# A mixture-of-experts stage whose first image is projected expert by expert

## The edit

The first image's 80 steps run with the expert outside and the tile inside, so each expert's weights serve five steps in a row. All its sums go into `qkv`; the second accumulator `qkv_odd`, and GpSimd's addition of the two, are left to the other images. Two low halves move behind the routing, and the second image's rows are loaded ahead of the sixth expert's weights instead of behind the last. Since the staging buffers lie in `ex_t`, which now holds weights for longer, ScalarE waits for all low halves before it first writes there.

```diff
             def run(b, s, attend, project, ahead):
                 for p, pieces in enumerate(PIECES):
-                    if project:
+                    if project and b + 1 == 0:
+                        expert(0, 0, p % NT, p // NT)
+                    elif project:
                         expert(b + 1, 1 - s, *divmod(p, E))
...
+            def load_normed(b):
+                sp.wait_ge(ssq_done, NT * b)
+                sp.wait_ge(xf_turned, NC * b)
+                sp.dma_start(h_ln[:], scratch["h2"][b]).then_inc(hl_loaded, 16)
+
             for e in range(E):
                 n = e % STAGES
+                if e == STAGES + 2:
+                    load_normed(1)
...
-            step(-2, True, False)
             step(-1, True, False)
...
-                if e == E - 1:
+                if b == 0 and e == E - 1:
+                    pool.wait_ge(q_acc, NT * e + t + 1)
+                    pool.sem_inc(qkv_done, 1)
+                elif e == E - 1:
...
                 if kind == "turn_ex":
+                    if b == 0 and n == 0:
+                        act.wait_ge(o_low, E)
...
-                n = NT * E * b + E * t + e
-                acc = qkv_odd[:, t % 2] if e % 2 else qkv[:, s, t]
+                n = NT * e + t if b == 0 else NT * E * b + E * t + e
+                acc = qkv_odd[:, t % 2] if e % 2 and b else qkv[:, s, t]
...
-                if e < 2:
+                if e == 0 or (e == 1 and b):
...
-                    dve.wait_ge(q_acc, n - 1)
+                    dve.wait_ge(q_acc, n - 1 if b else n - NT + 1)
...
-                    if kind == "route" and n in (1, 2):
-                        low_halves(n)
...
                 if kind == "route":
                     router(b, s, n)
+                    if b == 0 and n == ROUTE_PARTS - 1:
+                        low_halves(1)
+                        low_halves(2)
...
-                n = E * t + e
+                n = E * t + e if b else NT * e + t
```

More of the change, by code:

```diff
@@ L1134, in step @@
                 if load_ln:
[L1135 to L1138, removed]
+                    load_normed(b + 3)
+                if b >= 0:
                     sp.wait_ge(y_out, NT * (b + 1))
@@ L1270, in expert @@
                         dve.wait_ge(qkv_done, NT * b)
-                    elif t >= 2:
+                    elif t >= 2 and b:
                         dve.wait_ge(qkv_done, NT * b + t - 1)
                 dve.wait_ge(q_done, n + 1)
-                src = q_bank[:, (E * t + e) % 3, 0:W3]
-                if e < 2:
+                src = q_bank[:, (n - NT * E * b) % 3, 0:W3]
+                if e == 0 or (e == 1 and b):
                     nc.vector.tensor_scalar(acc, src, w[:, s, t, e:e + 1], None, ALU.mult).then_inc(q_acc, 1)
                 else:
-                    dve.wait_ge(q_acc, n - 1)
+                    dve.wait_ge(q_acc, n - 1 if b else n - NT + 1)
                     nc.vector.scalar_tensor_tensor(out=acc, in0=src, scalar=w[:, s, t, e:e + 1], in1=acc,
```

## The computation

```python
h = einsum('bhid,oi,od->bho', x, weighted_sum, weight)        # 16 images, 512 tokens, 256 channels
h = concatenate([h, txt], axis=1)                             # 640 tokens an image
h = h + attention(layernorm(h))
h = h + ffn(layernorm(h))

def ffn(x):                                                   # E = 16 experts, H = 128
    w = softmax over the experts that the router leaves in     # n x 16
    q, k, v = [einsum('ne,neh->nh', w, einsum('nc,ech->neh', x, p)) for p in (q_proj, k_proj, v_proj)]
    o = softmax(q @ k.T / sqrt(H)) @ v
    return einsum('enh,ehc->nc', einsum('ne,nh->enh', w, o), o_proj)
```

## Baseline

| what | value |
|---|---|
| profiled execution, own time | 3770.07 us |
| its span | 3768.3 us |
| PE (TensorE matmul) busy | 3524.8 us, 94% of the span |
| PEld (TensorE weight load) busy | 2939.1 us, 78% |
| DVE (VectorE) busy | 2879.0 us, 76% |
| ACT (ScalarE) busy | 975.3 us, 26% |
| POOL (GpSimd) busy | 731.7 us, 19% |
| first load of the expert stage issued | 1582.71 us |
| load of the last expert's weights used by ScalarE | 1644.47 us |

### Its profile

One profiled execution on the slowest core, in us unless ns is written; L12 is line 12 of the kernel. 1 busy time (PEld: TensorE's weight loads), 2 busy tenths in 40 slices (PEclk: granted clock), 3 DMA queues, 4 the chain that ended last, 5 costly groups with the idle time before them and its releaser, 6 DMA issues.

```text
span 3768.3 us, 66141 instructions
## 1 busy us (share of the span) xinstructions
PE 3524.8 (94%) x24532; PEld 2939.1 (78%) x24532; DVE 2879.0 (76%) x6401; ACT 975.3 (26%) x1442; POOL 731.7 (19%) x908
## 2 busy tenths in 40 slices
PE   6888849999999999689999999999999999999997
PEld 6888824555555555379999999999999999999995
DVE  7677668888888888266777877788778777777875
ACT  2444405555555555411001101100110110011001
POOL 2434432323232323220000000000000000000000
PEclk9999959999999999789999999999999999999998
DMA  5555353344334342130000000000000000000000
GB/s 189 188 199 197 142 151 83 98 98 97 99 94 102 94 102 70 40 94 1 22 8 15 22 22 8 15 22 8 22 15 22 8 15 22 8 22 15 15 1 21
DMA packets 99448, 232.02 MB, mean 62 GB/s; under 512 B 13329, under 2 KB 53905, under 8 KB 99153
## 3 DMA queue, kind: packets, MB, share of 16 engines
q1 hardware_dynamic: 99152, 228.00, 20.7%
HBM read 153.59 MB, written 74.38 MB: 60 GB/s over the span
## 4 chain that ended last, share of the span: by engine, by line
PE 53%; DVE 3%; issue 1%; DMA 1%; ACT 0%; POOL 0%; POOLq 0%; DVEq 0%; SPq 0%
PE c_q_ps L1455 11%; PE c_q_ps L1457 11%; PE c_q_ps L1456 11%; PE c_y_ps L1506 4%; PE c_y_ps L1507 3%; PE c_y_ps L1508 3%; PE c_y_ps L1490 2%; PE c_y_ps L1485 1%; DVE c_h_res L1429 1%; PE c_x_ps L1475 1%; PE c_x_ps L1476 1%; PE c_x_ps L1477 1%; PE c_x_ps L1528 1%; PE c_x_ps L1527 1%; PE c_x_ps L1517 1%
## 5 line engine op out<-in xcount | busy, mean ns | idle before, releaser
L1455 PE MATMUL c_q_ps<-c_p_hi,c_xt_hi 128*128 128x384 f32 x2560 | 891.1, 348 | 18.7 <-DVE c_qkv_odd L1279 7.9
L1457 PE MATMUL c_q_ps<-c_p_hi,c_xt_lo 128*128 128x384 f32 x2560 | 871.0, 340 | 0.0
L1456 PE MATMUL c_q_ps<-c_p_lo,c_xt_hi 128*128 128x384 f32 x2560 | 868.0, 339 | 0.0
L713 DVE TENSOR_REDUCE b_neg_max<-b_mx_ps 128x1 f32<-128x512 f32 (+3 forms) x1536 | 684.8, 483 | 113.0 <-PE b_mx_ps L814 78.5
L680 ACT ACTIVATE b_ex<-b_st_ps 128x1024 f32<-128x1024 f32 (+1 forms) x512 | 496.6, 971 | 453.6 <-PE b_st_ps L834 443.0
L1455 PEld LDWEIGHTS c_q_ps<-c_p_hi,c_xt_hi 128*128 128x128 f32 x2560 | 486.5, 190 | 57.2 <-DVE c_p_lo L1259 17.2
L811 PE MATMUL b_mx_ps<-b_ks,b_qs 96*128 96x512 bf16 (+3 forms) x1536 | 427.7, 317 | 87.5 <-DVE b_consts_bf L706 29.8
L1456 PEld LDWEIGHTS c_q_ps<-c_p_lo,c_xt_hi 128*128 128x128 f32 x2560 | 486.9, 190 | 25.2
L1457 PEld LDWEIGHTS c_q_ps<-c_p_hi,c_xt_lo 128*128 128x128 f32 x2560 | 486.2, 190 | 0.0
L1279 DVE SCALAR_TENSOR_TENSOR c_qkv_odd<-c_q_ps,c_w,c_qkv_odd 128x384 f32<-128x384 f32 x560 | 345.2, 616 | 103.2 <-PE c_q_ps L1457 88.1
L1279 DVE SCALAR_TENSOR_TENSOR c_qkv<-c_q_ps,c_w,c_qkv 128x384 f32<-128x384 f32 x560 | 345.2, 617 | 98.3 <-PE c_q_ps L1457 95.2
(11 more groups left out here) (181 smaller groups left out, 5571.3 us busy)
## 6 DMA issues: line engine op xcount, KB each, us to landing
a_x_in<-x_t SPq DMA_DIRECT2D x16, 2048.0 KB, 9.7
s_pieces<-a_pieces SPq DMA_DIRECT2D x16, 1920.0 KB, 7.5
b_qs<-s_pieces SPq DMA_DIRECT2D x64, 240.0 KB
b_ks<-s_pieces SPq DMA_DIRECT2D x64, 240.0 KB
s_h<-a_h SPq DMA_DIRECT2D x16, 640.0 KB, 10.6
s_v<-a_v_out SPq DMA_DIRECT2D x16, 640.0 KB, 3.4
b_qs<-s_pieces SPq DMA_DIRECT2D x64, 160.0 KB
b_ks<-s_pieces SPq DMA_DIRECT2D x64, 160.0 KB
```

What stands on the lines that cost most here:

```text
L713: last = nc.vector.tensor_reduce(neg_max[:, g % 2, j, to:to + 1], mx_bank[:, unit % 2, col:col + k1 - k0], AX.X, ALU.max, negate=True)
L1455: nc.tensor.matmul(dst, xt_hi[:, s, c, rows], p_hi[:, c, e], start=(c == 0), stop=False)
L1456: nc.tensor.matmul(dst, xt_hi[:, s, c, rows], p_lo[:, c, e], start=False, stop=False)
L1457: last = nc.tensor.matmul(dst, xt_lo[:, s, c, rows], p_hi[:, c, e], start=False, stop=(c == NC - 1))
```

## A guess before measuring

The prediction took TensorE to bound the expert stage except in its opening, where experts' arrival does; 15 us gained over 14 steps, less 1 us of stalls, gave 3754 us, 3747 to 3760 in 8 of 10 cases.

## Measured

Run time stayed within half a per cent, down by 0.37%.

The changed kernel takes 3754.57 us (median of 8 runs, 3746.76 to 3761.1) beside 3768.72 us of the kernel before (8 runs, 3763.6 to 3771.0): a ratio of 0.9963, 95% interval 0.9952 to 0.9974. That is 14.15 us, or 0.37%, less.

The account below looks back on a forecast made before the run.

Parts of the forecast that it names:

- an expert's way: Expert stage's opening: each of 16 experts arrives through load, rounding and split; TensorE's weight loads wait 17.2 us for low halves.
- the sum: Forecast reckoning from the first matmul after routing: 14 steps go from 32.1 us to about 17 us, 15 us gained.
- The 14 steps: Fourth to eighteenth step: 2.6 steps in 5 us of low clock, 11.4 in 11.9 us; about 17 instead of 32.1 us.
- The start: First accumulation after routing: hardly moves; routing ends two splits of 0.96 us earlier, but three splits now stand before it.
- What is given back: Second image's norm and routing: twelve splits, 11.5 us of VectorE, make it about 19.9 of 20 us busy; 1 us of stalls.
- Carried to the end: After the opening: second image's rows come early enough, and TensorE, full afterwards, carries the 15 us gain to the end.
- The additions that GpSimd no longer does: First image's additions of the two accumulators on GpSimd: claimed off the path; no size given.
- The way to the other side: VectorE overfills, TensorE's clock drops, 45 steps at 1.92 instead of 1.04 us: loses 40 us, 3793 us; slower 0.03.

## Looking back

### Why the prediction was right

**The main cause.** The kernel became 14.15 us faster because its first image no longer calls for a new expert's weights at every step (one tile by one expert, six matmuls), but at every fifth. In the old order 14 steps of the first tile's pass over the experts took 32.1 us, paced by the arrival of weights through three staging buffers; in the new one the same number of steps takes 17.2 us. That is 14.9 us, and the rest of the image gave none of it back. With the weights alone in the new order, and the sums, the accumulators and GpSimd's additions as before, the kernel took 3757.5 us: nearly all of the gain. And with ScalarE's rounding done five times over, the old order lost 19.9 us and the new one 3.8 us, so in the new order the weights' arrival is nearly hidden. One part of the change, the earlier load of the second image's rows, was not tried by itself; up to 2.6 us of the gain may belong to it, since in the old order these rows were loaded beside the last expert, whose load took 6.2 us instead of 3.6.

The prediction named load, rounding and split as an expert's way. The chain of work that ended last shows one link more: a buffer was loaded again only after GpSimd had taken the low half of the output weights (1.5 us of a turn of 6.3 us). That left the sum untouched, since it went from start to start of matmuls. Which link would have had to be shorter, or whether more buffers would have done the same, was not tried.

**The 14 steps.** The prediction worked from the pace of a step without waits (1.04 us at the full clock, 1.92 us at the half) and 5 us of half clock after the wait for routing, and came to about 17 us; measured were 17.2, with 5.6 us at the half clock. The 14.9 us gained fall into three parts, read from the starts of the matmuls. 9.3 us were waits that the profile names. About 2.7 us more went into stopping and starting again around them, 0.2 to 0.35 us at each of ten pauses. About 3 us were the clock: after pauses of 0.3 to 1.3 us from 1625 us on it fell at 1641 us and stayed low until 1651 us, so that some 22 matmuls took 0.32 instead of 0.17 us. Between 1640 and 1660 us the granted clock was 0.74 (a mean of the 1.2 and the 2.4 GHz level); in the changed kernel, without pauses, it was 1.00, which is 2.4 GHz. (Between 1620 and 1640 us it was 0.90 and 0.83: both begin at the low clock, behind the wait for routing.) The Trainium skill, "TensorE: Matmul & The Clock Gate", section "Loop structure matters more than you think", says that the loop nest decides whether matmuls stay warm, and shows a long wait for a transfer at every matmul as the nest that lets the clock drop. This trace agrees that the nest decides, with 0.74 against 1.00, and its pauses were short ones of at most 1.6 us.

**The start.** The prediction held that routing which ends two splits earlier does not move the first accumulation, since these splits and a third one still stand before it. Put back among the routing, the splits left the first accumulation at 35.36 us after the stage's first load, against 35.35 us, and the kernel at 3752.0 us. The move in the change has no part in the gain.

**What is given back.** The prediction allowed 1 us for stalls, since twelve splits of 0.96 us now lie among the second image's norm and routing, and put VectorE at 19.9 of 20 us in the fullest stretch. It was busy for 18.89 us there, and TensorE for 19.87. From the eighteenth step to the first image's end mark (the first transpose of its q and k) it took 75.4 us, against 76.8 us before. TensorE's waits in that stretch are small both times (0.8 us, 1.3 before), so no stalls were added. The clock, 0.98 for 20 us and 0.95 for 28 us before and 1.00 after, is worth about 1.8 us by estimate, enough for the difference; no run set it apart.

**Carried to the end.** From that transpose to the end of the span it is 2040.3 us before and 2040.9 us after: TensorE is nearly full there, and next to nothing is gained or lost. The additions that GpSimd no longer does were off the path, as forecast: with them back the gain stayed.

**The way to the other side** was that VectorE overfills, TensorE pauses and the clock falls for 45 steps. It did not come: VectorE still had 1.1 of 20 us free, and the clock stayed at 1.00. That the three PSUM banks helped to keep it away is likely, but no run had fewer.

**Luck in the number.** The forecast of 3754 us and the measured 3754.57 us lie closer together than the terms do. The changed kernel's runs spread from 3746.76 to 3761.1 us, and in the profiles the first image's stretch, from the stage's first load to that transpose, became 16.7 us shorter, where the forecast had 14; the earlier phases, which the change leaves alone, took 2.5 us longer in that execution.

### What to carry to other kernels

Where weights come in while they are first used, loop so that each arriving piece serves as many steps as its arrival takes time: one step of 1.04 us could not hide an arrival of 2.1 to 2.9 us, five could, and even 4.5 us nearly. Pauses of about 1 us between steps cost more than themselves, here about 2.7 us for stopping and starting again and about 3 us of lower clock on top of 9.3 us of waits. A wait that is put down to an accumulation may belong to a load that stands ahead of it in that engine's program; follow the chain before choosing what to speed up.

### What the hardware showed that was not expected

A matmul of 384 columns starts 320 ns after the one before it at the half clock (1.92 us for six) and 173 ns after it at the full clock (1.04 us for six): twice the clock made the steps 1.85 times as fast. The Trainium skill, "TensorE: Matmul & The Clock Gate", section "Wait — 56ns, not 53.3ns?", gives, for N columns, N / 1.2 GHz cold and N / 2.4 GHz + 2.5 ns warm, by which I estimate 320 and 162.5 ns; the first agrees with this trace, the second is 11 ns short of it.

A load of 512 KB that took 3.5 to 4.3 us from the release of its buffer to its use took 6.2 us for the last expert in the kernel before, while two loads of 640 KB were issued beside it. The change issues one of these two earlier, ahead of the sixth expert's load, so up to 2.6 us of the old order's 32.1 us may come from this meeting and not from the order of the steps (an estimate, 6.2 less the 3.6 us of an earlier load). No run tried that load alone.
